# ScalarE's Square of a feed-forward tile placed ahead of the exponentials of its slot

**Profiler page.** One profiled execution on the slowest core, in us unless ns is written; L12 is line 12 of the kernel. 1 busy time (PEld: TensorE's weight loads), 2 busy tenths in 40 slices (PEclk: granted clock), 3 DMA queues, 4 the chain that ended last, 5 costly groups with the idle time before them and its releaser, 6 DMA issues.

```text
span 827.0 us, 13877 instructions
## 1 busy us (share of the span) xinstructions
PE 677.8 (82%) x4856; PEld 434.9 (53%) x4856; DVE 593.7 (72%) x1060; ACT 525.1 (63%) x1455; POOL 504.4 (61%) x645
## 2 busy tenths in 40 slices
PE   8658778788889878888889878888889887877875
PEld 6425556455655545555555555555555655544432
DVE  4395765787677767787667767787677756878784
ACT  2435455776477557777577557777577667878540
POOL 2063535666666575677666575677566656777755
PEclk9958899999999999999999999999999999999999
DMA  9931020042323321241324221241222223222244
GB/s 315 366 114 66 13 76 20 20 100 67 70 58 94 86 57 39 60 106 46 71 58 105 73 63 41 62 106 37 69 59 58 71 58 56 60 58 59 45 77 102
DMA packets 109204, 65.37 MB, mean 79 GB/s; under 512 B 90775, under 2 KB 90775, under 8 KB 108495
## 3 DMA queue, kind: packets, MB, share of 16 engines
q1 hardware_dynamic: 108079, 64.49, 30.0%
q10 hardware_dynamic: 1056, 0.00, 0.1%
HBM read 35.12 MB, written 8.39 MB: 53 GB/s over the span
## 4 chain that ended last, share of the span: by engine, by line
PE 31%; DVE 28%; ACT 23%; issue 10%; POOL 5%; DMA 2%; SPq 0%; POOLq 0%; DVEq 0%; ACTq 0%
PE ps_a L405 12%; ACT prob L693 6%; PE ps_z L507 4%; PE ps_a L435 4%; DVE hid L866 4%; ACT q_h L708 4%; ACT L693 3%; ACT hid L700 3%; DVE ps_s L827 3%; PE ps_a L478 3%; DVE nmax L830 3%; PE ps_t L466 3%; DVE yw L850 3%; PE ps_s L456 2%; POOL hid L1106 2%
## 5 line engine op out<-in xcount | busy, mean ns | idle before, releaser
L1099 POOL TENSOR_TENSOR prob<-prob,pinv 128x480 f32<-128x480 f32 x128 | 126.3, 986 | 251.5 <-DVE pinv L835 251.5
L693 ACT ACTIVATE prob<-ps_s,nmax 128x120 f32<-128x120 f32 x512 | 179.3, 376 | 60.9 <-DVE nmax L830 56.7
L827 DVE COPY_PREDICATED_SCALAR ps_s<-hidden_key,masked_c 128x480 f32 x128 | 89.3, 698 | 71.2 <-PE ps_s L456 71.2
L866 DVE SCALAR_TENSOR_TENSOR hid<-ps_z,y_deq,b_row 128x512 f32<-128x512 f32 x119 | 87.9, 739 | 72.3 <-PE ps_z L507 72.3
L507 PE MATMUL ps_z<-w1T,q_xT 128*128 128x512 bf16 x476 | 124.1, 384 | 1.6 <-DVE hid L866 1.5
L522 PE MATMUL ps_y<-w2T,q_hT 128*128 128x512 bf16 x480 | 113.2, 380 | 0.3 <-DMA q_hT<-xn 0.3
L693 ACT ACTIVATION_READ_ACCUMULATOR prob<-ps_s,nmax 128x1 f32 x512 | 113.4, 221 | 0.0
L466 PE MATMUL ps_t<-ident,prob 128*120 128x128 f32 x512 | 81.3, 282 | 25.9 <-POOL prob L1099 25.5
L665 ACT COPY probT<-ps_t 120x512 f32<-120x512 f32 x128 | 76.8, 600 | 28.6 <-PE ps_t L466 28.6
L830 DVE TENSOR_REDUCE nmax<-ps_s 128x4 f32<-128x480 f32 x128 | 84.2, 658 | 4.4
L405 PE MATMUL ps_a<-xnT_h,wq_h 128*128 128x512 f32 x124 | 56.4, 455 | 36.6 <-DVE oT_l L795 27.9
(11 more groups left out here) (155 smaller groups left out, 1416.5 us busy)
## 6 DMA issues: line engine op xcount, KB each, us to landing
xn<-in_x_dram SPq DMA_DIRECT2D x8, 1024.0 KB, 5.3
x<-in_x_dram SPq DMA_DIRECT2D x32, 256.0 KB, 2.9
out_dram<-x SPq DMA_DIRECT2D x32, 256.0 KB, 2.6
hid<-in_L_ffn_w_dram SPq DMA_DIRECT2D x4, 1024.0 KB, 8.8
w2T<-in_L_ffn_w_dram SPq DMA_DIRECT2D x2, 1024.0 KB, 14.1
ctx_k<-in_ctx_dram SPq DMA_DIRECT2D x8, 240.0 KB, 3.9
ctx_k<-in_mask_Bx1xSxS_ik_dram SPq DMA_DIRECT2D x7, 240.0 KB, 2.8
wk_s<-in_L_xattn_wk_dram SPq DMA_DIRECT2D x1, 1024.0 KB, 8.7
```

The lines of the kernel that those rows point to most:

```text
L693: last = nc.scalar.activation(prob[:, n % 3, g * S2:(g + 1) * S2], ps_s[n % HG][:, g * S2:(g + 1) * S2], ACT.Exp, bias=nmax[:, n % 4, g:g ...
L827: v.copy_predicated(sc, hidden_key[:, k // T % 2, k % T].unsqueeze(1).to_broadcast([P, G, S2]), masked_c[:].unsqueeze(2).to_broadcast([P, ...
L866: v.scalar_tensor_tensor(hid[:, k % 2, c * CH:(c + 1) * CH], z_bank(FC * k + c)[:], y_deq[:, k % 8:k % 8 + 1], b1_row[:, c * CH:(c + 1) * ...
L1099: gp.tensor_tensor(pr, pr, pinv[:, n % 4].unsqueeze(2).to_broadcast([P, HG, S2]), ALU.mult).then_inc(s["prob_ready"], 1)
```

**Timings so far.**

- time, median of 3 runs: 831.91 us (831.60 to 832.36)
- profiled execution: 828.81 us, its span 827.0 us
- TensorE matmul (PE) busy: 677.8 us, 82%
- VectorE (DVE) busy: 593.7 us, 72%
- ScalarE (ACT) busy: 525.1 us, 63%
- GpSimd (POOL) busy: 504.4 us, 61%
- chain that ended last: PE 31%, DVE 28%, ACT 23%, issue 10%, POOL 5%, DMA 2%
- POOL rounding (L1106) waiting for the Square: 10.9 us in 15 waits

**Computes.**

```python
# x [8,512,512], ctx [8,120,512], mask [8,1,512,120]; D=512, 16 heads of 32, F=2048
def bitlinear(x, w, b):
    xq = act_quant(rmsnorm(x))     # rmsnorm: x * rsqrt(mean(x*x) + EPS); act_quant: 8-bit steps of max|x|/127
    wq = weight_quant(w)           # ternary weights
    return jnp.einsum('bsd,fd->bsf', xq, wq) + b

x = x + xattn(layernorm(x), ctx, ctx, mask, ...)   # q, k, v projections, masked softmax over 120 keys, wo
h = bitlinear(layernorm(x), w1, b1)
h = gelu(h)
x = x + bitlinear(h, w2, b2)
```

**Modification.**

`square_h` is called right before `exps` in ScalarE's slot instead of behind the probability and weight evacuations. The slot number and the wait inside `square_h` stay as they are, and no other engine's program is touched. The Squares of the last four tiles, behind the loop, stay where they are.

```diff
@@ -736,6 +736,9 @@
                     evac_q(*PROJ[n - 1][1:])
                 if n - 1 in TURNS and TURNS[n - 1][0] != "k":
                     evac_turn(TURNS[n - 1])
+                k = tile_at(n, SQ0)
+                if k is not None:
+                    square_h(k)
                 if n > 0:
                     exps(n - 1)
                 k = tile_at(n, ATT0)
@@ -748,9 +751,6 @@
                 if n == 1:
                     act.wait_ge(s["wo_in"], 16)
                     nc.scalar.copy(wo_h[:], stage.rearrange("p (k n) -> p k n", k=KD)).then_inc(s["wo_high"], 1)
-                k = tile_at(n, SQ0)
-                if k is not None:
-                    square_h(k)
                 if n in SUM_ACT_AT:
                     sum_abs(SUM_ACT_AT[n])
                 k = tile_at(n, GELU0)
```

**Estimate beforehand.** It took ScalarE's unbroken run up to the copy of probabilities to hold TensorE's attention product: 10 times 0.5 us is 5 us, about half taken up by slack, so 834.5 us, range 829.5 to 840.

**Effect.** Slower: a run takes 1.0% more time than it did.

| | before | after |
|---|---|---|
| median | 832.13 us (4 runs) | 840.43 us (838.93 to 843.08, 4 runs) |
| ratio | | 1.0102, 95% interval 1.0073 to 1.0131 |
| profiled execution, its span | 828.81, 827.0 us | 839.60, 837.8 us |

A forecast was written before the change was run, and what follows sets the result against it.

The forecast's parts named there:

- The exposed slots: Square slots with the value product (6) and of the last batch (4), where the attention product would start about 0.5 us later.
- The size of 0.5 us: Forecast delay of the attention product behind the later copy of probabilities, read in a value slot: start 457.05, copy ending 457.5.
- discount: In the ten exposed slots, about half of the 5 us was expected to be taken up by slack later in the slot.
- The rival, late exponentials: From the experiments, no chance given: late exponentials, holding VectorE's reciprocal and GpSimd's normalization, make the loss, not the late copy.

**Why the prediction was wrong.**

**Main cause.** ScalarE's copy of probabilities (L665) ends about 2 us later when the Square is ahead of it, and the attention product (L478) waits for that copy in ten slots. In the last batch it is a full cost: with the Square early in its four slots alone the kernel took 837.29 us against 831.36; with the same four early Squares but the copy ahead of them it took 830.72 against 831.55 us. So 5.9 of the 8.3 us come from the order of copy and Square there. The late exponentials are not needed for it: in a kernel with the exponentials in their old place, then the Square, then the copy, the product again starts 0.15 us behind the copy, and ScalarE's run of work up to the copy's end takes 10.35 us there, 10.50 with the exponentials late as well, and 8.45 before. The other 2.4 us arise ahead of the last batch, where the cause is shown only in part (below).

**What was right.** The direction (slower). No table load was added: 28 stand ahead of exponentials in both kernels, and the counts of instructions are equal. The Square did not wait for anything new. The exposed slots were the six with a value product and the four of the last batch: the product's waits for the copy went from 5 (6.2 us) to 10 (13.3 us). In a value slot the product was expected 0.5 us later, and the period grew by 0.64 us (19.46 to 20.10); the difference is the 0.14 us by which the product follows the copy. Periods with a query or key readout did not get slower at the same clock; two of the three kinds even got 0.1 to 0.2 us shorter. Rounding on GpSimd gained nothing, though its 10.9 us of waits for the Square were gone: in the value slot that was looked at it began 1.1 us behind the start of the attention product before, 0.8 us after, while the product itself was 0.64 us later. So it came 0.3 us later, where 0.7 had been expected.

**The step that failed.** It is the size of one term, in the sum for the slots in which nothing stands between Square and attention product: "10 times 0.5 us is 5 us, of which I expect about half to be taken up by slack later in the slot." The size of 0.5 us was read in one value slot and used for the last batch. In the value slot TensorE is busy until the old start of the attention product, with the value projection and a down-projection, so most of the copy's 2 us delay was already hidden. The last batch has no value projection there: before the change the product started 0.14 us behind the copy, that is, it waited for ScalarE alone. The trace of the kernel before had this in its list of waits, 0.43, 2.06, 0.42 and 2.05 us in these four slots, and none in a value slot. The term was worth 2.0 us in three of the four periods and 1.3 us in the other, 7.3 us in sum, of which the stretch behind gave 2.1 back; the prediction had 2 us for all four, before its discount. And the discount had no ground in these four periods: the run from the slot before's exponentials to the end of the copy has no pause on ScalarE, 8.45 us before and 10.50 us after. In the value slots the discount had a ground: the query period behind them gave 0.2 us of the 0.64 back. The measured 840.4 us lies just over the upper end of the range of 840.0.

The third period grew less because of a give-back on another engine. From the attention product to the next exponentials it took 9.86 instead of 10.65 us, and VectorE's subtraction of the mean in it 1.22 instead of 2.01 us, as GpSimd's rounding lay over less of it.

**What the prediction didn't have.** The granted clock. Ahead of the last batch the waits make 0.3 to 0.4 us net for each batch, about 2 us in sum, yet the Square early in the six value slots alone cost 5.8 us (837.32 against 831.55). In its trace three stretches from the product of slot 103 on, at 0.93, 0.88 and 0.82 of the full clock where the kernel before had 1.00, 1.00 and 0.90, are 6.0 us longer. In a fall the granted clock is half of full, the lower of its two levels: from 652.0 us on in this trace, a matmul of 512 columns that took 0.40 us takes 0.63 us. The next fall there begins with an attention product for which TensorE had stood 2.16 us. A single fall goes with 0.9 to 1.7 us of a period. The kernel before has this on its own: one key period took 21.83 us at 0.93 where its like took 20.48 us at 1.00. In the last batch of the changed kernel it is not the clock: its periods are at 0.92 where two of the kernel before's are at 1.00, but their 2.0 us are the 2.05 us of ScalarE's run, and the part from the attention product to the run's start did not grow (9.87 us against 9.94).

**The rival, late exponentials.** They are not what costs in the last batch, by the two runs of the main cause. Ahead of the last batch they have a part: with the copy late but the exponentials in their old place the kernel took 836.51 us (ratio 1.0070, 1.0042 to 1.0098) instead of 840.43 (1.0102, 1.0073 to 1.0131). Its value period was as long as in the changed kernel (20.09 us), but the query period behind it took 24.78 instead of 25.19 us (25.38 before), so that the late copy was given back in full, and only the late exponentials kept 0.4 us of each batch. The intervals overlap, so the traces carry this and the times do not. With the exponentials pushed back by one more copy in all slots the kernel took 849.10 us.

**What stays open.** The two halves add to more than the whole: 5.9 us (last batch) and 6.5 us (all the rest) against 8.3 us. Their intervals (4.0 to 8.2 and 4.5 to 9.0 us) allow it, and single executions of the second half went from 833.89 to 844.92 us. Why the clock falls more often with the Square early in the value slots was not isolated, nor whether copy or exponentials have to be late for it. With the copy alone late the mean clock of four executions was 0.955, against 0.954 for the kernel before in the same runs, which speaks for the exponentials but is too few to show it.

**What to carry to other kernels.**

Moving an operation ahead within an in-order engine delays by its full length all that it passes; so list what it passes and ask, for each of these, who stands directly behind it. Do that for every stage apart: the slot of the steady state, where another engine's work hid most of the delay and only 0.64 of 2 us showed, gave a part of this back one period later (all of it where the exponentials were not late), and was no measure for the last batch, where the passed copy was the only thing the next engine waited for (2.0 of 2 us). A wait that the list of releasers already shows before the change, even one of 0.4 us, says that the slack is zero: here the slots with waits of 0.4 and of 2.1 us before the change both took the delay in full.

**What the runs showed of the hardware.**

**VectorE's subtraction of the mean ends 0.3 us behind the GpSimd rounding that was running when it began.** The same instruction (128x512, f32, SBUF to SBUF) took 0.49 us where nothing lay over it and 0.84, 1.19, 1.94 and 2.01 us elsewhere. In a value slot of the changed kernel the rounding ended at 277.89 us (275.99 and 1.90) and the subtraction at 278.16; with the copy ahead of Square and exponentials they ended at 281.98 and 282.26. In both the gap is about 0.27 us, whenever the subtraction had begun. Where the rounding's second instruction began only after the subtraction, it did not hold it: in the last batch before the change the subtraction ended at 713.06 us, 0.27 us behind the rounding's first instruction (710.82 and 1.97) and well ahead of the end of the second (712.87 and 1.94). Its sum over the kernel was 27.7 us before, 24.7 us after, and 32.4 us with copy and Square ahead of the exponentials in all slots. The Trainium skill, "SBUF — State Buffer", section "SBUF: two separate sides", says that VectorE and GpSimd share one pair of ports, which a VectorE instruction wants when it is in a two-port mode or has two inputs in SBUF (against a GpSimd instruction that reads SBUF), and which the engine that starts first holds for its whole instruction, the other standing still meanwhile. The traces agree with such a hold: the start moved, the end stayed with GpSimd's; which mode the subtraction runs in they do not show.

**A change of tables costs its load and no more.** In the slot of the last batch after the change the Square ended at 751.26 us, the load took from 751.37 to 752.65, and the first exponential began at 752.67. The Trainium skill, "ScalarE: Activation LUTs", section "What ACT_TABLE_LOAD costs", gives about 1283 ns for the load, which the trace has (1.28 us), and some 1380 ns of drain on top, about 2.66 us for a switch. The trace leaves no room for the latter: from the Square's end to the exponential are 1.41 us, in which the read of the Square's sum ends too (751.36 us), and the measurement decides.
